# Products that nobody reads on TensorE, at the start and around one border of a vision tower

### Which function is being tuned?

```python
h = patches @ W.T + b                        # 768 -> 256, start of the kernel
h = h + attention(layernorm(h))
x = act_qdq(layernorm(h))                    # scale from the largest |x| of all rows
up, gate = act_qdq(x @ Wu.T), act_qdq(x @ Wg.T)
gate = act_qdq(gate * u16(sigmoid(gate)))
o = act_qdq(gate * up)                       # the gated products
h = h + o @ Wd.T                             # 768 -> 256
...                                          # second attention, mixture of 32 prototypes
```

### What does the change do?

Three calls of a new helper put products on TensorE whose results no one reads: five at the start of the patch phase, as soon as a cleared tile (`v_diag`) can serve as input; nine in the mix phase, after 21 of the 24 pieces; and six at the head of the down phase, ahead of the first real product. They write banks that real products overwrite later (`hy`, `kv`), or one of their own (`mix_unread`).

```diff
+def unread_products(nc, bank, still, moving, count):
+    for _ in range(count):
+        nc.tensor.matmul(bank[:, 0:D], still, moving, start=True, stop=True)
...
         @block.tensor                                   # patch_phase
         def _(pe):
+            pe.wait_ge(consts_ready, 1)
+            zeros = v_diag[:].rearrange("p a b c d -> p (a b c d)")
+            unread_products(nc, hy, zeros[:, 0:P], zeros[:, 0:D], 5)
             pe.wait_ge(w_patch_loaded, 16)
...
+        unread = ctx.enter_context(nc.psum_tensor("mix_unread", [P, 512], F32))
         block = ctx.enter_context(nc.Block())           # mix_phase
+
+        @block.tensor
+        def _(pe):
+            pe.wait_ge(mixed, FC * UNITS - 3)
+            unread_products(nc, unread, keep["identity"][:, :], keep["ffn_down"][:, 0], 9)
...
                     mm.then_inc(fused, 1)               # down_phase, tensor
 
+            unread_products(nc, kv, keep["identity"][:, :], w_down[:, 0], 6)
             over(pe, step, (NOW,), 0, PEEL)
```

### What does the profiler show before the change?

How to read it: one execution, slowest core, us unless ns; L and a number is a source line. 1 busy time by engine, 2 the same in 40 slices (tenths; PEclk the granted TensorE clock), 3 DMA queues, 4 the chain that set the end, 5 groups by cost and what they waited for, 6 DMA issues and landing times. The chain is left out here.

```text
span 1183.6 us, 29498 instructions
## 1 busy us (share of the span) xinstructions
PE 1046.9 (88%) x8239; PEld 718.2 (61%) x8239; DVE 948.6 (80%) x2999; ACT 767.3 (65%) x1930; POOL 359.4 (30%) x1154
## 2 busy tenths in 40 slices
PE   5999999997799999500999999999999999899998
PEld 4667777775444444200787555555555555799997
DVE  2998889887377699898535799999899997777774
ACT  2787878786434399896332688787877778444442
POOL 1135555553000000000001444444454553433430
PEclk9999999999799999855999999999999999899999
DMA  5111111110000046582000100000000000000000
GB/s 213 42 55 41 54 40 53 40 40 1 1 0 0 1 155 210 186 249 89 32 1 0 44 1 0 0 0 2 2 1 0 0 0 2 11 27 23 27 27 32
DMA packets 23724, 50.22 MB, mean 42 GB/s; under 512 B 3536, under 2 KB 8688, under 8 KB 23664
## 3 DMA queue, kind: packets, MB, share of 16 engines
q1 hardware_dynamic: 23520, 48.72, 12.7%
q10 hardware_dynamic: 144, 0.79, 0.2%
HBM read 32.72 MB, written 16.78 MB: 42 GB/s over the span
## 5 line engine op out<-in xcount | busy, mean ns | idle before, releaser
L1903 PE MATMUL down_out<-ffn_down,x_all 128*128 128x256 f32 x312 | 71.3, 390 | 72.4 <-ACT x_all L1887 72.1
L1903 PEld LDWEIGHTS down_out<-ffn_down,x_all 128*128 128x128 f32 x312 | 59.5, 195 | 84.3 <-ACT x_all L1887 73.8
L1167 PE MATMUL layer_pj<-ffn_gate,layer_xT 128*128 128x384 f32 x256 | 99.7, 512 | 1.4 <-ACT layer_xT L1243 1.4
L343 PE MATMUL patch_hy<-patch_w_patch,patch_patches 128*128 128x256 f32 x384 | 91.5, 390 | 6.9 <-DMA patch_patches<-in_patches 6.9
L1554 PE MATMUL wide_prod<-x_all,ffn_gate 128*128 (+1 forms) x192 | 86.8, 610 | 0.7 <-ACT x_all L1587 0.7
L343 PEld LDWEIGHTS patch_hy<-patch_w_patch,patch_patches 128*128 128x128 f32 x384 | 72.9, 197 | 16.1 <-DMA patch_w_patch<-in_w_patch 6.9
L1554 PE MATMUL wide_prod<-x_all,ffn_up 128*128 (+1 forms) x192 | 82.6, 592 | 0.0
L1249 ACT ACTIVATE layer_probs<-layer_sc 128x512 f32<-128x512 f32 x128 | 69.5, 595 | 1.9 <-PE layer_sc L1189 0.4
L1343 POOL TENSOR_TENSOR layer_sumsq<-layer_sumsq,layer_half_eps 128x20 f32<-128x20 f32 x64 | 18.3, 286 | 159.9 <-ACT layer_guess L1286 159.9
L1593 ACT COPY gate<-wide_prod 128x512 f32 (+1 forms) x48 | 28.1, 586 | 57.4 <-PE wide_prod L1554 57.4
L1554 PEld LDWEIGHTS wide_prod<-x_all,ffn_up 128*128 128x128 f32 x192 | 36.5, 190 | 45.9 <-issue 44.5
(11 more groups left out here) (278 smaller groups left out, 3004.9 us busy)
## 6 DMA issues: line engine op xcount, KB each, us to landing
patch_patches<-in_patches SPq DMA_DIRECT2D x32, 384.0 KB, 3.1
up_rows_dram<-wide_magic_x SPq DMA_DIRECT2D x48, 256.0 KB, 2.0
x_all<-up_rows_dram SPq DMA_DIRECT2D x24, 512.0 KB, 4.5
out<-experts_result SPq DMA_DIRECT2D x32, 128.0 KB, 1.7
patch_w_patch<-in_w_patch ACTq DMA_DIRECT2D x1, 768.0 KB, 5.9
patch_ffn_raw<-in_ffn_gate SPq DMA_DIRECT2D x1, 768.0 KB, 6.9
patch_ffn_raw<-in_ffn_up SPq DMA_DIRECT2D x1, 768.0 KB, 8.3
patch_ffn_raw<-in_ffn_down SPq DMA_DIRECT2D x1, 768.0 KB, 9.6
```

Of the source, the lines that this page charges most:

```text
L343: mm = pe.matmul(hy[:, 0:D], patches[:, s, c], w_patch[:, c], start=c == 0, stop=c == PC - 1)
L1167: mm = pe.matmul(pj[:, 0:QKV], xT[:, s, c], w_qkv[late][:, c], start=c == 0, stop=c == KC - 1)
L1903: mm = pe.matmul(out[:, s, 0:D], whole[:, s, c], w_down[:, c], start=c == 0, stop=c == FC - 1)
```

### What were the times without the change?

| what | value |
|---|---|
| median of three runs | 1187.41 us (1185.7 to 1188.51) |
| profiled execution | 1185.38 us, span 1183.6 us |
| TensorE busy | 1046.9 us (88%) |
| VectorE busy | 948.6 us (80%) |
| ScalarE busy | 767.3 us (65%) |
| first product of tile 0 starts | 6.93 us |
| TensorE idle around the mix phase | from 490 to 560.05 us |

### What was predicted before the run?

The prediction took the start and the border to be bound by waiting chains, with TensorE entering both cold. Its terms, 2.4 + 0.5 - 0.7, summed to 2.2 us saved: 1185.2 us forecast, range 1182.8 to 1187.8.

### What happened to the run time?

The edit hardly moved the run time (-0.36%).

The kernel with the change takes 1183.35 us (median of six runs, 1181.64 to 1183.89), the kernel before 1188.0 us beside it (six runs, 1185.7 to 1190.2). The ratio is 0.9964, with a 95% interval of 0.9953 to 0.9976: between 2.9 and 5.6 us are saved.

The account below looks back on a forecast made before the run.

Parts of the forecast that it names:

- Tile 0 of the patch phase: At the kernel's start, six products after five unread ones take 2.5 us instead of 4.97, 2.4 us off the path.
- That five are enough: At the start, five unread products of 0.83 us, ending by 5.5 us before the loads land, leave the clock high.
- Tile 1's products: Second six products at the start may gain 1.3 us (3.88 to 2.5) unless the clock falls again; 0.5 counted.
- The border: Down phase's head: tiles 0 and 1 quicken unpaid, the clock can fall while TensorE idles before tile 2; 0.7 us lost.
- Tile 2 starts whatever TensorE does: Down phase: tile 2 starts at 569.02 us regardless, since VectorE rounds it only after the tables, whose wait ends at 566.95.
- The sum: Whole kernel: 2.4 at tile 0 plus 0.5 at tile 1 minus 0.7 at the border, 2.2 us saved.

### Why was the prediction right in its direction and wrong at the border?

The main cause: products that nobody reads bring TensorE's clock to the higher level, or keep it there, where real products follow, at two places. One is the start of the kernel; the other is the border, the stretch from the end of the mix phase to the first tiles of the down phase. Beside 1187.27 us for the kernel before, the five products at the start alone took 1185.51 us, and the fifteen at the border alone (nine in the mix phase, six ahead of the down phase) 1185.61 us. With the five at the start and the six ahead of the down phase the kernel takes 1183.11 us, 0.9961 of the time before; the whole change takes 1183.35 us, 0.9964. So the nine in the mix phase can be left out.

- **Tile 0 of the patch phase: right, a little smaller than summed.** I expected its six products to go from 4.97 to 2.5 us. They took 2.83 us in two of the three profiles with the five products ahead and 4.37 us in the third; eight profiles without the five have 4.46 to 5.46 us. The first projection behind them starts at 18.78 us on average in the three and at 20.41 us in the eight, so 1.6 us are gained. With one column in place of 256 the five gained nothing (1187.87 us) and left tile 0 at 4.77 us: it is TensorE's work that raises the clock. That five are enough was assumed: in the trace of the kernel before, six products in a row, 4.97 us, had all run at the slow rate, and in one of the three profiles five were hardly enough.
- **Tile 1's products: wrong.** I counted 0.5 us of them. They took 4.25 us where they had taken 3.88, since the clock fell in the idle stretch ahead of them again (a granted clock of 0.64 from 13 to 14 us). Up to the first projection the pair of profiles gained 1.77 us, where I had counted 2.9.
- **The border: the wrong sign.** I counted a loss of 0.7 us: quick products would leave TensorE idle for some 4 us before tile 2 of the down phase, and the clock could fall there. The failed step is that idle stretch, twice. First, the unread products themselves hold tile 0 back, to 4.40 us behind the first load of the next phase's tables from 3.27 (560.22 - 555.82; 560.05 - 556.78). The idle stretch was 2.16 us, and with the six it was 1.35 to 2.16 us in four profiles. Second, I charged the fall to the change, while it is a cost of the kernel before. Its one profile had no fall, but two of the three profiles whose border is that of the kernel before show one, and tiles 2 and 3 take 7.13 us there in place of 5.45. With the six none of four shows it. Four unread products in just that stretch, and nothing else, took the kernel to 1184.7 us.
- **"Tile 2 starts whatever TensorE does": half right.** It starts 11.14 to 11.90 us behind the first table load in the four profiles with the six (11.51 on average), and 11.39 to 12.48 in the seven without (11.98). In nine of the eleven, VectorE waits for the last table; in the other two that wait is gone, and in one of them, where only the nine are kept and run after 3 of the 24 pieces, it waits 5.07 us for tile 0's slow products.
- **The sum:** I counted 2.4 + 0.5 - 0.7 = 2.2 us, and the time fell by 4.3 us (0.0036 of 1188.0). The border added where I had subtracted, so the gain is about twice what I forecast. Of the reasons only that of the start held; that the time still lies within my range, from 1182.8 us, is luck, as none of them spoke for a gain at the border.

What the border is worth can be estimated from the profiles. In the three with the border of the kernel before, tile 2 starts 12.24, 12.11 and 12.48 us behind the first table load, and two of them lose another 1.68 us by the fall (7.13 - 5.45): 13.4 us on average. With the six it is 11.51 us, or 1.9 us less, beside the 1.7 us that the border alone gained. Three and four profiles are few, so this is an estimate.

Why one pair of profiles shows only 2.1 us: the clock's falls differ between executions. Around a stretch that the change doesn't touch, from 310 to 320 us, the granted clock was 0.75 before and 0.51 after, which gave 0.8 us back; from 1010 to 1020 us it was 0.57 and 0.67, which gained 0.8. Of 72 runs of the kernel before beside the experiments, 23 had a mean granted clock of 0.951 to 0.955 and took 1188.5 to 1190.4 us. Of the 41 runs with the six or with the filled stretch none did. But of the 45 with only the five full products or only the nine just two did, while it was four of the 12 with products of one column. So these runs become rare with full products at any of the places, and their loss is not shown to be the fall at the border. No profile caught such a run, so where it loses its clock stays open.

They also make the median of the kernel before differ between the sets of runs (1187.2 to 1188.6 us), and with it the gain of a part taken alone. Beside the highest median the six alone took 0.9981, the nine alone 0.998 and the filled stretch 0.9966; against the runs there without a low mean clock (1186.84 us) they gain 0.8, 0.9 and 2.1 us. The nine alone, run again, took 0.9995, and 0.9994 where they run after 3 of the 24 pieces in place of 21; but these kernels lose 0.9 us in later products for a reason that is not shown, so what the nine do by themselves stays open.

How the six keep the clock while the idle stretch is no shorter is not shown either: 1.87 us of idle time were followed by a fall in one profile, and 1.88 us in another were not. One difference that the rows show is the work just ahead of the stretch: 6.96 us of products where the clock fell, and 9.70 us, unread and real ones, where it stayed. No run tests whether that is the reason.

The Trainium skill (TensorE: Matmul & The Clock Gate, section "What's actually happening") says that the observation behind the clock doesn't start anew with a kernel, so that the point where the clock rises varies from run to run. The rows agree: tile 0 took 2.83 and 4.37 us behind the same five products.

### What carries over to other kernels?

Where TensorE waits for a chain of other engines, read the granted clock where its next long stretch begins: products that nobody reads paid here where they ran right up to it, or to within 1.3 us of it at the start. The nine, which ended 5 us before it, left the first real products as slow as without them. Look for the short idle stretch inside the first steps as well; filling 1.9 us there gained 2 us or more. A gain that hangs on the clock's falls needs several executions, of the kernel before too: a single profile before may be one in which the fall didn't come, and what you then book as a new risk is a cost already paid. And a kernel before that is slow by chance beside one set of runs makes every part look like a gain.

### What I had not expected of the hardware

The granted clock can fall after an idle stretch as short as 1.87 us, and stay after one of 1.88 us in another execution. The column of the granted clock says 1.00 from the start of the span until the first fall, yet the first six products took 0.83 us each (4.97 us), twice the 0.42 us at the higher level: at the start the duration is the evidence, not that column. Five products of one column took 2.29 us, and the six real products behind them still took 4.77 us.
